# Values a double slot later, in one stretch with the turns and the scores

### What does this kernel compute?

```python
x = x + _L0_xattn_ref(_layernorm(x), ctx, ctx, W_proj, b_proj)   # 16 heads of 32, window of 64 keys each side
x = x + _L0_ffn_ref(_layernorm(x), ...)
...
# _L0_ffn_ref: 8 steps over 512 rows, width 512
ft = sigmoid(xt @ wf.T + c @ uf.T + bf); it = sigmoid(xt @ wi.T + c @ ui.T + bi); gt = tanh(xt @ wc.T + c @ uc.T + bc)
c = ft * c + it * gt
...
h = tanh(x @ wo.T + c_final @ uo.T + bo)
```

### What was edited?

In a double slot before, TensorE's order is: both turns, two products, both scores, both values, ten products, with the projection (at `s == 0`) right behind the values. After, it is: first turn, both values of the double slot before, second turn, both scores, five products, the projection at `s == 0`, seven products. The values' multiplication and the split of its result (`mult`, `halves`) go from `s == 2` to the start of the next `s == 0`. The side transposes of a slot go from the end of the double slot before into the slot's own, ahead of the masks; both reciprocals now stand ahead of `ln1`, `resid` and `stat2`. The second turn of a double slot goes to the bank `ps_m` and no longer to one of the score banks.

```diff
-            steps.extend(("turn", m) for m in both)
-            if s == 0:
-                tile_steps("ln1", i + 2)
+            back = [m for m in (n - 2, n - 1) if FIRST_TWO <= m < SLOTS]
+            steps.extend(("turn", m) for m in both[:1])
+            steps.extend(("value", m) for m in back)
+            steps.extend(("turn", m) for m in both[1:])
+            steps.extend(("score", m) for m in ahead)
+            if s == 0 and i - 1 >= SENT:
+                tile_steps("mult", i - 1)
+                tile_steps("halves", i - 1)
+            late_sides = [m for m in both if m >= FIRST_TWO + 2]
+            steps.extend(("sides", m) for m in late_sides[:1])
             cells(2)
...
             gates(2)
-            steps.extend(("score", m) for m in ahead[:1])
+            steps.extend(("sides", m) for m in late_sides[1:])
...
-            steps.extend(("score", m) for m in ahead[1:])
+            steps.extend(("mask", m) for m in ahead)
...
             steps.extend(("exp", m) for m in ahead)
-            steps.extend(("value", m) for m in both)
-            if s == 0:
-                tile_steps("proj", i - 1)
-            else:
-                tile_steps("mult", i)
             gates()
             renew()
             cells(3)
-            steps.extend(("recip", m) for m in ahead[:1])
             if s == 0:
+                tile_steps("proj", i - 1)
+            gates()
+            steps.extend(("recip", m) for m in ahead)
+            if s == 0:
+                tile_steps("ln1", i + 2)
                 tile_steps("resid", i - 1)
                 tile_steps("stat2", i - 1)
-            else:
-                tile_steps("halves", i)
-            steps.extend(("recip", m) for m in ahead[1:])
-            if s == 0:
                 tile_steps("send", i)
-            steps.extend(("sides", m) for m in ahead[:1])
             if s == 0 and i + 1 >= TURNED_X:
                 tile_steps("query_norm", i + 1)
...
             gates(3)
-            steps.extend(("sides", m) for m in ahead[1:])
...
-        ps_turn = [ps_g[0] if n < OWN_BANKS else ps_a[n % 2 if n >= FIRST_TWO else 0] for n in range(SLOTS)]
+        ps_turn = [ps_g[0] if n < OWN_BANKS else ps_m if n >= FIRST_TWO and n % 2 else ps_a[0] for n in range(SLOTS)]
```

More of the change, by code:

```diff
@@ L310, in bass_xattn_ffn @@
             tile_steps("mult", i)
-        if n == FIRST_CELL:
-            tile_steps("ln1", i + 2)
         if s == 3 and i >= WHOLE:
@@ L320, in bass_xattn_ffn @@
             steps.append(("split_proj", PAIR * (n - FIRST_CELL)))
+        if n == FIRST_CELL:
+            tile_steps("ln1", i + 2)
         steps.extend(("split", c) for c in SPLIT_AT.get(n, []))
@@ L735, in _ @@
                         pe.wait_ge(masked, HPG * (i - i % 2))
-                        pe.wait_ge(turned_a, i - i % 2)
+                        pe.wait_ge(turned_a, i - i % 2 - 1)
                     else:
@@ L765, in _ @@
                     if i >= FIRST_TWO:
+                        tile = i // G
                         pe.wait_ge(masked, HPG * (i - i % 2 + 2))
+                        if i % 2:
+                            pe.wait_ge(recip_out, SENT)
+                            pe.wait_ge(x1_done, tile - 1 + (i % G) // 2)
+                            pe.wait_ge(x2_lo, split_by(tile - 1))
+                            pe.wait_ge(q_ready, min(tile + 1 + (i % G) // 2, TURNED_X))
                     else:
@@ L829, in _ @@
                             pe.wait_ge(q_ready, min(i + 2, TURNED_X))
+                            pe.wait_ge(turned_a, min(G * (i + 1) + 2, SLOTS))
                         for k in range(G):
@@ L837, in _ @@
                     need(pe, column_turned, len([n for n in row_at if n < G * (i + 1) + 2]))
+                    if i + 1 >= SENT:
+                        pe.wait_ge(turned_a, min(G * (i + 1) + 4, SLOTS))
                     for k in range(G):
@@ L922, in _ @@
                     act.wait_ge(turned, i + 1)
-                    need(act, valued, i - i % 2 if i >= FIRST_TWO else i)
+                    need(act, valued, i - 1 if i >= FIRST_TWO + 2 else i - i % 2 if i >= FIRST_TWO else i)
                     act.activation(own_home[i], ps_turn[i][:, :].rearrange("p (a q) -> p a q", a=HPG), ACT.Copy)\
@@ L1023, in _ @@
                     dve.tensor_tensor(queries[:, :, :], queries[:, :, :], rstd, ALU.mult).then_inc(q_ready, 1)
-                if kind == "score":
+                if kind == ("mask" if isinstance(i, int) and i >= FIRST_TWO + 2 else "score"):
                     t = i // G % TT
@@ L1055, in _ @@
                     dve.wait_ge(expd, HPG * (i + 1))
-                    dve.wait_ge(valued, i - i % 2 if i >= FIRST_TWO else i)
+                    dve.wait_ge(valued, i - 1 if i >= FIRST_TWO + 2 else i - i % 2 if i >= FIRST_TWO else i)
                     if i == OWN_BANKS:
```

### What did one profiled run look like?

How to read it: one execution, slowest core, us unless ns; L and a number is a source line. 1 busy time by engine, 2 the same in 40 slices (tenths; PEclk the granted TensorE clock), 3 DMA queues, 4 the chain that set the end, 5 groups by cost and what they waited for, 6 DMA issues and landing times.

```text
span 938.0 us, 21983 instructions
## 1 busy us (share of the span) xinstructions
PE 920.3 (98%) x7842; PEld 716.9 (76%) x7842; DVE 674.8 (72%) x2275; ACT 476.4 (51%) x1430; POOL 205.7 (22%) x236
## 2 busy tenths in 40 slices
PE   8999999999999999999999999999999999999998
PEld 5555567677887788888787888778777888888887
DVE  6888997888779977997799878987798531143222
ACT  6888676655555554555465555555555321131222
POOL 4575322211111111111111111111101100003444
PEclk9999999999999999999999999999999999999999
DMA  9565224224453453534543444334433150049862
GB/s 300 167 189 157 86 80 108 82 75 128 132 139 112 130 132 92 144 106 130 134 140 109 127 115 127 100 108 109 98 99 92 49 165 0 1 169 385 321 235 101
DMA packets 139348, 123.58 MB, mean 132 GB/s; under 512 B 46824, under 2 KB 104168, under 8 KB 137704
## 3 DMA queue, kind: packets, MB, share of 16 engines
q1 hardware_dynamic: 138520, 121.91, 43.3%
q10 hardware_dynamic: 720, 0.27, 0.2%
HBM read 87.70 MB, written 34.46 MB: 130 GB/s over the span
## 4 chain that ended last, share of the span: by engine, by line
PE 88%; DVE 6%; ACT 2%; issue 2%; DMA 1%; SPq 0%; POOL 0%; DVEq 0%; ACTq 0%
PE ps_g L702 18%; PE ps_g L704 17%; PE ps_g L703 17%; PE ps_a L749 5%; PE ps_a L771 5%; PE ps_m L702 3%; PE ps_v L792 3%; PE ps_m L704 3%; PE ps_m L703 3%; PE ps_m L824 2%; PE ps_a L704 2%; PE ps_a L702 2%; PE ps_a L703 2%; PE ps_v L797 2%; ACT probs L919 2%
## 5 line engine op out<-in xcount | busy, mean ns | idle before, releaser
L919 ACT ACTIVATE probs<-probs,rowmin 128x192 f32<-128x192 f32 (+1 forms) x512 | 239.5, 470 | 114.4 <-DVE rowmin L1031 114.4
L1031 DVE CUSTOM_DVE_ANT_0 probs<-ps_a,mask 128x192 f32<-128x192 f32 (+1 forms) x512 | 166.1, 386 | 28.2 <-PE ps_a L749 26.4
L702 PE MATMUL ps_g<-state_hi,gate_w 128*128 128x512 f32 x336 | 133.6, 398 | 0.0
L704 PE MATMUL ps_g<-state_hi,gate_w 128*128 128x512 f32 x336 | 131.1, 390 | 0.0
L703 PE MATMUL ps_g<-state_lo,gate_w 128*128 128x512 f32 x336 | 130.9, 389 | 0.0
L1066 DVE STREAM_TRANSPOSE keys<-probs 32x128 f32<-32x128 f32 x420 | 125.5, 299 | 5.6 <-issue 0.2
L966 ACT ACTIVATE gate<-ps_g,bias 128x512 f32<-128x512 f32 x84 | 57.6, 686 | 105.6 <-PE ps_g L704 104.9
L919 ACT ACTIVATION_READ_ACCUMULATOR probs<-probs,rowmin 128x1 f32 x512 | 96.4, 188 | 0.0
L681 POOL TENSOR_TENSOR attn_lo<-recip,attn_hi 128x512 fp32r<-128x512 f32 x23 | 29.7, 1290 | 276.6 <-ACT attn_hi L932 276.6
L924 ACT ACTIVATE probs_t<-ps_a 128x512 f32<-128x512 f32 x108 | 59.3, 595 | 61.0 <-PE ps_a L771 61.0
L702 PE MATMUL ps_g<-x2t_even,gate_w 128*128 128x512 f32 x192 | 80.0, 417 | 0.0
(11 more groups left out here) (220 smaller groups left out, 1725.4 us busy)
## 6 DMA issues: line engine op xcount, KB each, us to landing
values<-ctx_rows SPq DMA_DIRECT2D x34, 256.0 KB, 4.4
xr<-x SPq DMA_DIRECT2D x32, 256.0 KB, 3.8
keys<-ctx_t SPq DMA_DIRECT2D x16, 512.0 KB, 4.1
x_dram<-xr SPq DMA_DIRECT2D x32, 256.0 KB, 2.5
gate_w<-x2t_dram SPq DMA_DIRECT2D x8, 1024.0 KB, 10.3
keys<-ctx_t SPq DMA_DIRECT2D x16, 384.0 KB, 3.4
x2t_dram<-x2t_even SPq DMA_DIRECT2D x12, 512.0 KB, 4.1
x2t_dram<-x2t_odd SPq DMA_DIRECT2D x12, 512.0 KB, 4.4
```

What stands on the lines that cost most here:

```text
L702: pe.matmul(ps, lhs[0], rhs[0], start=start, stop=False)
L704: return pe.matmul(ps, lhs[1], rhs[0], start=False, stop=stop)
L919: act.activation(row, row, ACT.Exp, bias=rowmin[:, i % 2, h:h + 1], scale=-1.0, accum_out=rowsum[:, i // G % 2, i % G, h:h + 1]).then_inc( ...
L1031: dve.tensor_tensor_reduce(probs[:, i % 2, h, 0:SEEN[t]], ps_a[h][:, score_at[i]:score_at[i] + SEEN[t]], mask[:, MASK0[t]:MASK0[t] + SEEN[ ...
```

### How fast was the old version?

| | |
|---|---|
| median of 3 runs | 939.93 us (938.3 to 940.12) |
| profiled execution | 939.89 us, its span 938.0 us |
| TensorE matmul busy | 920.3 us (98%) |
| VectorE busy | 674.8 us (72%) |
| ScalarE busy | 476.4 us (51%) |
| GpSimd busy | 205.7 us (22%) |
| chain that ended last, TensorE's share | 88% |

### Did it help?

The kernel now needs 3.4% more time.

The kernel after takes 972.08 us (median of 4, 967.17 to 974.1) against 939.38 us before: a ratio of 1.034, interval 1.032 to 1.036. It is 32.7 us slower.

The account below looks back on a forecast made before the run. The prediction took TensorE to bound the kernel in the double slots. From 940 us it took 5 us for saved switches and added 2 us for stalls, giving 937 us, range 929 to 950.

Parts of the forecast that it names:

- VectorE's slack, and stalls of 1 to 3 us in all: Inner tiles: normalised queries are ready 3.3 us before the scores; the change about uses this up, stalling some of eleven tiles.
- The terms that were set against the slack: Inner tiles: scores about 0.5 us nearer, multiplication 0.7 us ahead of the normalisation, VectorE waiting 1.65 us at reciprocals; 2.85 us used.
- One stretch in place of two, 0.18 us saved in each double slot and 0.05 to 0.1 us taken back by changes of tile shape: TensorE, 46 double slots: two switches of about 0.09 us saved in each, 8.3 us; 4 to 6 us remain after tile-shape changes.
- The sign of the sum: TensorE's stretch in 46 double slots: switches saved less tile-shape changes was forecast as a gain of 4 to 6 us.
- the term for the changes of shape: Inside TensorE's one stretch: more changes of tile shape than before, estimated to take back 0.05 to 0.1 us.
- The projection should not wait: Projection in the double slot: five products ahead of it give multiplication and split 3.4 us more, so no wait.
- The strongest way to slower: Eleven inner tiles: gate and blend over 1 us later, TensorE waits about 1.2 us at scores, 13 us against 5; 948 us.

### Why was the prediction wrong?

The prediction was 937 us, 929 to 950; the kernel took 972.08 in place of 939.38. Of the 32.7 us, 18.5 us are more waiting of TensorE, about 6 us are switches between kinds of work on TensorE, and 7 to 8 us are clock.

*The main cause* is that the scores wait for ScalarE's copy of the first turn, which empties the bank that the scores write. This copy stands in ScalarE's queue behind a step that needs VectorE's last work in the double slot (the copy of the high half of the turned rows), and the change made VectorE about 2.5 us later there. With that one step of ScalarE moved behind the copies and nothing else altered, the kernel took 955.46 us in place of 972.08: 16.6 us. The waits for the copy went from 11.0 to 0.5 us, and the rest of those 16.6 us is clock: time times mean granted clock went from 963 to about 952.5 us, 10.8 us less, and in the profiled execution of the kernel after TensorE fell to 1.2 GHz behind waits of 2 us in two places. That VectorE's work came on to the path by the change is shown by leaving out half of the side transposes of inner tiles: it takes 20.8 us off the kernel after (951.25 us) and 1.6 us off the kernel before (938.24 us).

*VectorE's slack, and stalls of 1 to 3 us in all.* The step that failed first is the slack. The mechanism was right in part, as VectorE's lateness does make the scores wait, but the slack was taken against the scores by way of the queries alone, 3.3 us. The second way to the same scores, over ScalarE's queue, had 0.32 us left in the kernel before (copies ended at 521.08, scores began at 521.40), and it was not looked at. Waiting grew by 18.5 us, of it 11.0 us by this way and 5.6 us by the queries; another 3.3 us is one wait for VectorE's residual sum at 190 us, in the first double slot. The terms that were set against the slack came out in part: VectorE stands idle for 1.68 us at the reciprocals (1.65 predicted), but the scores came only 0.2 us nearer to the first turn (2.34 us behind it before, 2.13 after without a wait) in place of 0.5. The queries, ready 1.0 us ahead of the next first turn before, are ready 1.45 us behind it, 2.45 us later; the idle time and the multiplication (0.68 us) add up to 2.36.

*One stretch in place of two, 0.18 us saved in each double slot and 0.05 to 0.1 us taken back by changes of tile shape.* The sign of the sum was wrong, by the term for the changes of shape. The two switches to and from products are saved, but behind each turn there now stands work of another tile shape. In the kernel before, in a double slot without a projection, the turns, the scores and the first values ran so on TensorE (start, duration, instruction, tile, shape):

```profile
493.94 1.03 PE L771 MATMUL ps_a<-ident,probs 128*128 128x128 f32 x8
494.74 0.48 PE L702 MATMUL ps_g<-x2t_even,gate_w 128*128 128x512 f32 x1
...
496.28 0.91 PE L749 MATMUL ps_a<-keys,queries 32*64 32x192 f32 x32
497.12 0.43 PE L792 MATMUL ps_v<-probs_t,values 128*32 128x128 f32 x8
...
498.13 0.50 PE L702 MATMUL ps_g<-x2t_even,gate_w 128*128 128x512 f32 x1
```

and after, in a stretch without a wait:

```profile
520.57 0.60 PE L777 MATMUL ps_a<-ident,probs 128*128 128x128 f32 x4
521.10 0.43 PE L798 MATMUL ps_v<-probs_t,values 128*32 128x128 f32 x8
...
522.11 0.66 PE L777 MATMUL ps_m<-ident,probs 128*128 128x128 f32 x4
522.70 0.91 PE L749 MATMUL ps_a<-keys,queries 32*64 32x192 f32 x32
523.53 0.50 PE L702 MATMUL ps_g<-state_hi,gate_w 128*128 128x512 f32 x1
```

Before, the eight transposes of both turns took 0.80 us together; after, the first four take 0.53 us up to the values and the last four 0.59 us up to the scores, 1.12 us in all. That is 0.32 us more against 0.18 us saved. As a whole: 498.13 less 493.94 is 4.19 us, less two products (six steps of 0.227 us) 2.83 us; after it is 523.53 less 520.57, 2.96 us. So the stretch costs 0.13 us in each of 46 double slots, 6 us. That fits a run with ScalarE's step behind the copies and the second reciprocal behind the statistics: it took 952.47 us, 11.9 us more than the kernel before beside it (940.6), and 5.7 us of that are more waiting, so that about 6 us are left. Splitting the turns is not what costs, as rows of the kernel before show, ahead of the double slots:

```profile
163.38 0.60 PE L771 MATMUL ps_a<-ident,probs 128*128 128x128 f32 x4
163.73 0.48 PE L702 MATMUL ps_g<-x2t_even,gate_w 128*128 128x512 f32 x1
...
165.21 0.60 PE L727 MATMUL ps_m<-ident,tile_row 128*128 128x128 f32 x4
165.73 0.58 PE L749 MATMUL ps_a<-keys,queries 32*64 32x128 f32 x16
```

Four transposes take 0.35 us up to a product, whose tile is 128*128 like theirs, and 0.52 us up to scores, whose tile is 32*64. The price could have been read there. That the tile shape makes the difference is read from rows; no run isolates it.

The Trainium skill states "Mode switching requires drain" (TensorEngine Tiling (Array Packing), section Key Properties). The rows agree that a change of tile shape costs time: 0.52 to 0.59 us in place of 0.35 behind four transposes.

*The clock* had no term in the sum. It costs 3.1 us in the profiled execution and 8 to 9 us at the median, 7 to 8 us more than in the kernel before.

*The projection should not wait*: this was right, no wait stands ahead of its matmuls in the trace of after.

*The strongest way to slower* named waits of TensorE at the scores in inner tiles, 13 us of them, and had the net at 948 us. Such waits came to 16.6 us, most of them by a way that it did not name; the saving turned into a loss, and the clock came on top.

### What carries over to other kernels?

When a wait for data moves closer to the work that makes the data, follow every engine between them in its own order: what stands ahead of the step in that engine's queue, and what that waits for. A slack has to be read for each way to the waiting instruction, and the shortest one counts; here one had 3.3 us and the other 0.32 us. Taking two groups of work together saves switches only if it does not bring in dearer ones: here two switches of 0.09 us were saved, and the changes of tile shape behind the two turns cost 0.32 us.

### What did the runs show that was not expected?

A wait can cost more than itself. With the one step of ScalarE moved behind the copies, the granted clock behind a 3.3 us wait at 190 us was 0.50 from 192 to 196 us (1.2 GHz) and 0.99 from 196 to 200 us. In the profiled execution of the kernel after, the same wait of 3.3 us was followed by no drop (1.00 from 188 to 204 us), and waits of 2.0 us were followed by one in two of four places. Why some waits are followed by a drop and others are not stays open. Executions of that one program differ by 7 us (967.17 to 974.1), and time times mean granted clock by 1 us (963 to 964).

With the second reciprocal put back behind the statistics, VectorE's second normalisation of the queries took 1.66 us beside an addition of GpSimd that had begun 0.40 us ahead of it (349.51 and 349.91), in place of 0.69 us. The Trainium skill (SBUF — State Buffer, section SBUF: two separate sides) has the two engines share a pair of ports as an exclusive lock for the whole instruction, in cases that include a VectorE operation with two inputs in SBUF against a GpSimd operation that reads SBUF. These rows agree: the normalisation ended at 351.57, 0.56 us after the addition at 351.01. In the kernel after, where the normalisation (535.36) began 0.35 us ahead of the addition (535.71), it took 0.69 us.
